# Repeated matmuls of constants in TensorE's waits at four stage heads and behind the routing's ranks

**Trace summary.** The page is one execution under the profiler, slowest core; times in us unless marked ns, Lnnn a source line. Parts: engine busy times, 40 slices in busy tenths (PEclk is TensorE's granted clock), DMA queues, the critical chain, the costliest instruction groups (busy, mean ns, idle before and its releaser), DMA issues. The chain is left out here.

```text
span 1075.5 us, 22901 instructions
## 1 busy us (share of the span) xinstructions
PE 889.9 (83%) x7680; PEld 659.1 (61%) x7681; DVE 555.1 (52%) x1351; ACT 387.3 (36%) x1094; POOL 227.9 (21%) x347
## 2 busy tenths in 40 slices
PE   4888838999998709999994899999956999996487
PEld 2444416777776708999994677777733566664264
DVE  3999954554543614344341455545424777764322
ACT  1344413444343401212210243333323676664511
POOL 2666631000000450000001211111012323230100
PEclk9999968999999558999998899999977999998655
DMA  4894021000000021111123200000000000000001
GB/s 166 292 376 150 15 65 53 13 8 7 11 4 2 2 78 40 35 34 39 34 68 89 50 12 12 14 10 5 1 15 8 8 12 8 11 0 1 0 30 49
DMA packets 40026, 49.10 MB, mean 46 GB/s; under 512 B 6884, under 2 KB 34812, under 8 KB 39976
## 3 DMA queue, kind: packets, MB, share of 16 engines
q1 hardware_dynamic: 36472, 39.46, 11.3%
q0 software_dynamic: 2640, 7.21, 2.0%
q10 hardware_dynamic: 864, 1.77, 0.5%
HBM read 36.07 MB, written 12.34 MB: 45 GB/s over the span
## 5 line engine op out<-in xcount | busy, mean ns | idle before, releaser
L766 DVE TENSOR_REDUCE a_smax<-a_p_s 128x4 f32<-128x512 f32 x128 | 82.0, 684 | 63.8 <-PE a_p_s L889 63.8
L774 DVE TENSOR_SCALAR a_q_t<-a_p_q,constants,a_q_bias 128x128 f32<-128x128 f32 x128 | 43.8, 405 | 98.7 <-PE a_p_q L831 98.7
L706 ACT ACTIVATE a_prob<-a_p_s 128x512 f32<-128x512 f32 x128 | 66.1, 602 | 67.6 <-PE a_p_s L938 67.6
L1267 PEld LDWEIGHTS e_p_h<-e_xs_t,e_w_now 128*128 128x128 f32 x736 | 87.8, 196 | 2.0 <-issue 0.9
L1267 PE MATMUL e_p_h<-e_xs_t,e_w_now 128*128 128x128 f32 x736 | 88.0, 279 | 0.5 <-ACT e_xs_t L1184 0.5
L1253 PE MATMUL e_p_y<-w,e_hidden_t 128*128 x368 | 83.2, 379 | 0.0
L1253 PEld LDWEIGHTS e_p_y<-w,e_hidden_t 128*128 128x128 f32 x368 | 68.1, 190 | 8.6
L1189 ACT ACTIVATE e_hidden_t<-e_p_h,e_b_now 128x128 f32<-128x128 f32 x92 | 26.3, 368 | 112.3 <-PE e_p_h L1267 112.3
L170 POOL TENSOR_SCALAR a_rstd<-a_mv 128x1 f32<-128x1 f32 x32 | 6.1, 190 | 279.1 <-DVE a_mv L789 279.1
L1205 DVE TENSOR_SCALAR e_hidden_t<-e_p_h,e_b_now 128x128 f32<-128x128 f32 x92 | 25.9, 345 | 73.8 <-PE e_p_h L1267 73.8
L1357 POOL TENSOR_TENSOR p_norm<-p_norm,constants 128x12 f32<-128x12 f32 x16 | 37.1, 2320 | 117.3 <-DVE p_norm L1496 117.3
(11 more groups left out here) (273 smaller groups left out, 1979.5 us busy)
## 6 DMA issues: line engine op xcount, KB each, us to landing
w<-in_w_w SPq DMA_DIRECT2D x16, 1024.0 KB, 12.2
tokens_by_expert<-l_zero SPq DMA_DIRECT2D x23, 128.0 KB, 3.6
e_xs<-tokens_by_expert SPq DMA_DIRECT2D x23, 128.0 KB, 2.0
experts_output<-e_y POOLq DMA_DIRECT2D x23, 128.0 KB, 2.0
x<-in_x_seq SPq DMA_DIRECT2D x4, 512.0 KB, 5.4
x_by_sequence<-x SPq DMA_DIRECT2D x16, 128.0 KB, 1.7
x<-x_by_sequence SPq DMA_DIRECT2D x4, 512.0 KB, 6.3
out<-s_result SPq DMA_DIRECT2D x16, 128.0 KB, 1.7
```

The source lines that it names most:

```text
L706: nc.scalar.activation(prob[:, i, :], p_s[i][:], ACT.Exp).then_inc(exp_ready, 1)
L766: nc.vector.tensor_reduce(smax[:, i, 0:4], halves(p_s[i][:]), AX.X, ALU.max).then_inc(max_ready, 1)
L774: t = nc.vector.tensor_scalar(q_t[:, half, parity], p_q[:, half * P:(half + 1) * P], k.const("parity")[:, parity:parity + 1], q_bias[:, ha ...
L1267: t = nc.tensor.matmul(o, w1_now[:, s, i, j * P:(j + 1) * P], xs_t[:, i, :], start=i == 0, stop=i == KD - 1)
```

**Starting point.**

| quantity | value |
|---|---|
| time, median of 3 runs | 1080.66 us (1078.72 to 1082.16) |
| profiled execution: time, span | 1077.12 us, 1075.5 us |
| TensorE (PE) busy | 889.9 us, 83% |
| VectorE (DVE), ScalarE (ACT), GpSimd (POOL) busy | 52%, 36%, 21% |
| mean granted TensorE clock | 0.9 |

**Reference program.**

```python
x = x + linear_attention(layernorm(x))                  # 16 heads of 64, softmax over the keys' width, causal sums
x = x + cross_attention(layernorm(x), ctx)              # 16 heads of 16, softmax over 128 context tokens
x = x + top1_experts(layernorm(x))                      # 8 experts: 256 -> 1024 -> relu -> 256, one per token
x = x + window_attention(layernorm(x))                  # 16 heads of 16, causal window of 64
x = x + perceiver_attention(ctx, layernorm(x), mask)    # 4 heads of 64, keys from context and latents
x = x + sentence_experts(x)                             # one of 8 experts per sequence: 256 -> 64 -> relu -> 256
```

**Modification.** A helper repeats a matmul with nothing but constants as operands: the 128x128 bfloat16 matrix of ones as weights and 512 columns of the `select` table as moving data. It writes a PSUM bank that the stage overwrites later, with `start=True`. It stands ahead of TensorE's first wait in cross attention (40 times), window attention (60) and the perceiver (30), behind the wait for the expert weights in `experts` (16), and behind the rank matmuls in `route` (100). Nothing else is changed.

```diff
+def keep_busy(k, pe, spare, count):
+
+    with pe.Fori(0, count // 2):
+        for _ in range(2):
+            k.nc.tensor.matmul(spare, k.ones, k.const16("select")[:, 0:512], start=True, stop=True,
+                               skip_group_check=True)
...
@@ softmax_attention
         @block.tensor
         def _(pe):
+            keep_busy(k, pe, p_s[0][:], 40 if cross else 60)
             if cross:
                 pe.wait_ge(k.loaded["wa0"], 16 * 6)
...
@@ route
             t.then_inc(rank_ready, 1)
+            keep_busy(k, pe, p_t[0][:], 100)
...
@@ experts
             pe.wait_ge(k.loaded["ffn"], 16 * (2 * E + 1))
+
+            keep_busy(k, pe, p_y[:], 16)
...
@@ perceiver
         @block.tensor
         def _(pe):
+            keep_busy(k, pe, p_s[:, 0, :], 30)
             pe.wait_ge(k.loaded["wp"], 16 * 5)
```

**Outcome.** The edit hardly moved the run time (+0.28%).

The changed kernel takes 1084.55 us (median of 20 runs, 1081.17 to 1087.59) against 1081.20 us (20 runs, 1077.82 to 1085.23) for the kernel before: a ratio of 1.0028, 95% interval 1.0017 to 1.0039, so 1.8 to 4.2 us slower. The profiled execution took 1084.65 us, its span is 1083.0 us. The mean granted clock rose from 0.90 to 0.925, and the kernel is slower all the same.

A forecast was written before the change was run, and what follows sets the result against it. Stage heads were taken as bound by loads, normalisation and the first tile's chain through TensorE, not its throughput; cross attention +1.5, window attention +3.2, perceiver 0 and experts -0.5 were summed to +4 us: 1084.5 us, range 1077 to 1091.

The forecast's parts named there:

- The sum: Four stages' filler lateness less time given back by the raised clock: +4 us in all.
- The prediction's step for this stage: Window attention: filler runs to 598.4 us where work began at 593.0, 5.4 late, 2 to 2.4 back: +3.2 us.
- Cross attention was put at +1.5 us: Cross attention: filler ends at 166.7 us where work began at 162.5, 4.2 late, 2.7 back up to the first scores.
- the claim that the unfilled stage gets its clock 4 us after dense work begins: Cross attention without filler: the clock came back about 4 us after dense work began at 164.4 us.
- The experts' stage was put at -0.5 us: Experts' stage: the 16 fillers end at 406.5 us against 405.1, and about 2.2 us come back.
- The perceiver was put at 0: Perceiver: filler runs from 791.7 to 800.2 us against 798.1, 2 us late, 2 us back.
- The strongest other side: Clock rises within about 1 us of filler; heads 2, 3, 0 us late, 9.5 back: about 1076 us; faster by over 0.3%: 0.19.

**Why the prediction was right, and where it missed.**

The forecast was 1084.5 us and slower; measured were 1084.55 us and 1.8 to 4.2 us slower. The chances were 0.48 for slower by over 0.3%, 0.33 for within 0.3% and 0.19 for faster: at +0.28% (0.17 to 0.39) the result lies just inside the second class, and the interval reaches into the first. The sum had one term for the filler (the repeated matmuls of constants) of each stage. One of the four is about right; three were off, in directions that cancel, so that the total came out so close is luck.

**The main cause: the filler ahead of window attention outlasts the wait.** The first real matmul stands behind the 60 repetitions in TensorE's program and comes 5.3 us later, from the stage's start, than in the kernel before; by the first scores the raised clock has given 2.0 us back. With only these 60 in the kernel it took 1085.83 us against 1081.94, +0.40% (0.23 to 0.57), no less than the whole change's +0.28% (0.17 to 0.39). The stage took 212.1 to 212.2 us in all four traces with 60, and 208.3 and 208.5 in two without. With 36 instead, which end as the tile comes, it took 206.5. The prediction's step for this stage, 5.4 us late, 2 to 2.4 us back, +3.2 in sum, holds; the stage's whole difference is +3.75.

**Cross attention was put at +1.5 us and costs about 0.5.** The lateness was sized nearly right: 11.45 us of filler where 10.6 were reckoned, and a first real matmul 5.0 us late instead of 4.2, measured from the stage's start. The first scores were 2.8 us late, so 2.2 us came back instead of 2.7. What failed is the claim that the unfilled stage gets its clock 4 us after dense work begins. In two of three traces without filler it got it about 14 us after the projections began, and the stage took 196.8 and 196.9 us instead of 193.8; the filled stage took 196.2 to 196.6. With filler, then, the stage is spared a late clock rise that the one trace of the kernel before did not show. The 0.5 us is a difference of means of three readings, and depends on how often the late rise comes; the runs with both heads filled and with window attention's alone, +0.48% and +0.40%, also leave little for cross attention, but their intervals are wide.

**The experts' stage was put at -0.5 us and costs 1.0.** The prediction's own figures, 1.4 us late and 2.2 us back, make -0.8; the sum stays near +4 either way. The failed step is that the 16 repetitions would run at full clock and end 1.4 us after the tile. The 100 behind the ranks end 5.1 us ahead of them, the clock falls about 3.2 us into that gap, and the 16 take 5.99 us instead of 3.4. The stage took 181.9, 181.2 and 181.2 us in the traces with both the 100 and the 16, and 180.3, 180.6 and 180.3 with neither; with the 16 alone taken out it fell from 181.9 to 180.6. With 112 behind the ranks and 8 in the stage, so that TensorE idles for 1 us between them, it fell to 178.1: in that trace the bridge is worth 2.2 us.

**The perceiver was put at 0 and gains 2.8 us.** Without filler the stage took 207.0, 206.8 and 209.6 us, with 30 it took 205.6, 203.7 and 205.6. Lateness and give-back at the first tile do nearly cancel as reckoned: the first tile's queries are transposed 20.8 us from the stage's start before and 20.6 after. The gain comes later (the third tile's at 46.6 us before and at 45.1 after, and the stage of that trace became 1.4 us shorter). The step that failed is that the sum stopped at the first tile: over the stage's first 60 us the clock falls and rises several times, and its mean there is 0.77 to 0.79 in the three traces without filler and 0.89 to 0.91 in those with 30. Why the filler spares the later falls was not isolated.

Together: +3.75, +0.5, +1.0 and -2.8 make +2.5 us, inside the measured 1.8 to 4.2. With window and cross attention's filler alone the kernel was 0.48% slower, with the other three places alone 0.09% faster (0.24% faster to 0.05% slower, so no clear difference).

**The strongest other side** was that the clock would rise within a microsecond of filler, for 1076 us. It rose 3.8 us after the filler's start in window attention and 5.4 us after it in cross attention. That it was the length and not the idea that cost time is shown by fitted counts: 20, 36, 20 and 8 repetitions (cross attention, window attention, perceiver, experts) and 112 behind the ranks gave 1071.28 us against 1080.98, 0.8% faster than the kernel before. Of the 9.7 us the perceiver has 5.4 in that kernel's trace, more than a head's give-back explains.

**What to carry to other kernels.**

Work put into an in-order engine's wait is free only up to the end of the wait: size it from the trace by the stretch between the stage's first instruction and the first real operation, with the first 3 to 5 us at the slow pace (0.43 us each here; the clock rose 3.3 to 5.4 us after the filler's start) and the rest at the fast one (0.21), because everything beyond costs nearly its full length (12.1 us for 60 more repetitions in window attention), while the clock gave only about 2 us back at a head. The 100 repetitions that ended 5 us or more ahead of the experts' work brought nothing alone (180.56 us for the stage, 180.34 to 180.65 without them): the clock was down again by then. Time a stage that starts at a low clock in several traces before a difference in it is believed: unfilled cross attention differed by 3.1 us between runs.

**What the runs showed of the hardware that was not expected.**

- The clock's rise is not at a fixed distance from the start of work. After the filler's start it came at 3.8, 3.3 and 5.4 us (window attention, perceiver, cross attention of the change); in unfilled cross attention at about 3.9 us after the projections begin in one trace, and about 14 us after them in two others, with TensorE busy for 3.7 to 4.0 us of each 4 us. The Trainium skill, "TensorE: Matmul & The Clock Gate", section "Part 1: The HAM clock gate (the "warmup" mystery)", says that the number of slow matmuls varies from run to run of the same kernel; the traces agree: here the same stage, with the same code, spent about 10 us more at half clock in two of three traces.
- This may be a good part of the scatter of the times: the kernel before ranges over 7.4 us (1077.82 to 1085.23), and cross attention alone has lengths 3.1 us apart with the same code. It was not shown run by run.
- A raised clock does not always last through a pipeline's start: with 20 repetitions ahead of cross attention it fell about 8.8 us after the filler's end, while real work was under way (TensorE was busy for 2.6 of 4 us in a window that ended 0.4 us before the fall). The first scores had come 1.3 us earlier than in the kernel before (12.2 against 13.5 us from the stage's start), and the stage ended 0.35 us longer, so 1.6 us were lost behind them. The low stretch of about 3.4 us can cost at most 1.7 us by this estimate (half of its length), which fits; it was not isolated.
